# Front of a latent-attention kernel: heads 0 to 3 first, the latents ahead of heads 4 to 7, rope in three parts

## The edit

The loads of w_kc_q and W_qr come in quarters of four heads instead of halves. The first quarter, the first half of W_kr, four heads of Wq and the rope table are issued first, then batch 0's latents, then heads 4 to 7, then the rest. The products of heads 0 to 3 run to their latent queries before the first keys; those of heads 4 to 7 stand between the first eight scores, and of heads 8 to 15 some stand between later scores and the rest behind the last. Sixteen dummy products stand at the start instead of ten, and further ones, 4, 3, 8 and three times 2, in between. Rope of batch 0 is cut into tiles 0 to 4 and 5 to 8 (VectorE) and 9 to 12 (GpSimd). ScalarE's and VectorE's moves follow the new order. Some banks change hands.

```diff
 
     def loads(self, sp):
         src = self.core.src
-        sp.wait_ge(self.s_raw0, 1)
         def latents(b):
 
             sp.dma_start(self.raw[b][:, 0:KT - 1, :],
                          src["ctx"][b, 0:(KT - 1) * P, :].rearrange("(p t) d -> p t d", t=KT - 1)).then_inc(self.s_ctx_in[b], 16)
             sp.dma_start(self.raw[b][0:KLAST, KT - 1, :], src["ctx"][b, (KT - 1) * P:KEYS, :]).then_inc(self.s_ctx_in[b], 16)
-        sp.dma_start(self.wkcq[:, 0], src["wkcq"][0]).then_inc(self.s_aw[0], 16)
-        sp.dma_start(self.wqr[:, 0], src["wqr"][0]).then_inc(self.s_aw[0], 16)
-        for n in range(2):
+        def key_query(q):
+
+            sp.dma_start(self.wkcq[:, q], src["wkcq"][q]).then_inc(self.s_aw[min(q, 2)], 16)
+            sp.dma_start(self.wqr[:, q], src["wqr"][q]).then_inc(self.s_aw[min(q, 2)], 16)
+
+        def query(n):
 
             cols = slice(4 * n * DK, (4 * n + 4) * DK)
             sp.dma_start(self.wq[:, 0, :, cols], src["wq"][0][:, :, cols]).then_inc(self.s_wq[n], 16)
+        key_query(0)
         sp.dma_start(self.wkr[:, 0:4], src["wkr"][0]).then_inc(self.s_wkr[0], 16)
-        sp.dma_start(self.table[:], src["rope_table"]).then_inc(self.s_tab, 16)
+        query(0)
+        sp.dma_start(self.table[:], src["rope_table"]).then_inc(self.s_ctx_in[0], 16)
+        sp.wait_ge(self.s_raw0, 1)
         latents(0)
-        sp.dma_start(self.wkcq[:, 1], src["wkcq"][1]).then_inc(self.s_aw[1], 16)
-        sp.dma_start(self.wqr[:, 1], src["wqr"][1]).then_inc(self.s_aw[1], 16)
+        key_query(1)
+        query(1)
+        for q in (2, 3):
+            key_query(q)
         sp.dma_start(self.wkr[:, 4:8], src["wkr"][1]).then_inc(self.s_wkr[1], 16)
         sp.dma_start(self.wq[:, 1], src["wq"][1]).then_inc(self.s_wq[2], 16)
         latents(1)
...
-        b, t0, t1 = ((0, 0, 8), (0, 8, KT), (1, 0, KT))[part]
+        b, t0, t1 = ((0, 0, 5), (0, 5, 9), (0, 9, KT), (1, 0, KT))[part]
...
+        eng.wait_ge(self.s_ctx_in[b], 32 if b else 48)
+        done = self.s_prod[part // 2]
...
     def project_weights(self, pe, hg, j):
 
-        if j == 0:
-            pe.wait_ge(self.s_aw[hg], 32)
+        q, i = 2 * hg + j // 2, 2 * (j % 2)
+        if j % 2 == 0:
+            pe.wait_ge(self.s_aw[min(q, 2)], 64 if q >= 2 else 32)
         for cc in range(2):
             for k in range(2):
                 last = pe.matmul(self.bank_at[hg][64 * k:64 * k + 64, j * P:(j + 1) * P],
-                                 self.wqr[:, hg, cc, 2 * j + k, :], self.wkcq[:, hg, cc, 2 * j + k, :],
+                                 self.wqr[:, q, cc, i + k, :], self.wkcq[:, q, cc, i + k, :],
                                  start=(cc == 0), stop=(cc == 1))
-        if j == 3:
+        if j % 2:
             last.then_inc(self.s_at, 1)
 
...
 
     def weights_tensor(self, pe, norm, norm_banks):
         pe.wait_ge(self.core.s_idle, 1)
-        self.core.keep_warm(pe, self.bank_q[0], 10)
+        self.core.keep_warm(pe, self.bank_q[0], 16)
+        for j in range(2):
+            self.project_weights(pe, 0, j)
         pe.wait_ge(self.core.s_ident, 1)
         norm.tensor(pe, norm_banks)
-        for j in range(4):
-            self.project_weights(pe, 0, j)
+        self.core.keep_warm(pe, self.bank_q[0], 4)
+        self.key_weights(pe, 0, 0)
         norm.wait_out(pe)
         for i in range(4):
             self.heads_queries(pe, 0, i, norm.xT)
+        self.core.keep_warm(pe, self.psS[0], 3)
         for part in range(2):
-            self.key_weights(pe, 0, part)
+            self.latent_queries(pe, 0, part)
+        self.core.keep_warm(pe, self.psS[0], 8)
+        for j in (2, 3):
+            self.project_weights(pe, 0, j)
+        self.keys_tensor(pe, 0, 0)
+        self.key_weights(pe, 0, 1)
+
+        pe.wait_ge(self.s_ones, 2)
+        pe.wait_ge(self.s_Qlo, 1)
+        pe.wait_ge(self.s_khi, 1)
+        self.score(pe, 0, 0)
+        for i in range(2):
+            self.heads_queries(pe, 1, i, norm.xT)
+        self.keys_tensor(pe, 0, 1)
+        for i in (2, 3):
+            self.heads_queries(pe, 1, i, norm.xT)
+        self.keys_tensor(pe, 0, 2)
+        pe.wait_ge(self.s_khi, 2)
+        pe.wait_ge(self.s_t2s, 2)
+        self.score(pe, 0, 1)
+        self.keys_tensor(pe, 0, 3)
+        pe.wait_ge(self.s_khi, 3)
+        self.score(pe, 0, 2)
+        for part in range(2):
+            self.latent_queries(pe, 1, part)
+        pe.wait_ge(self.s_khi, 4)
+        for i in range(3, 16):
+            if i == 8:
+                pe.wait_ge(self.s_Qlo, 2)
+            self.score(pe, 0, i)
+            if 5 <= i < 9:
+                self.project_weights(pe, 1, i - 5)
+            elif 9 <= i < 12:
+                self.core.keep_warm(pe, self.bank_Q[1], 2)
+            elif i >= 12:
+                self.heads_queries(pe, 2, i - 12, norm.xT)
+        for part in range(2):
+            self.key_weights(pe, 1, part)
         for i in range(4):
-            self.heads_queries(pe, 1, i, norm.xT)
-        for n in range(2):
+            self.heads_queries(pe, 3, i, norm.xT)
+        for n in (2, 3):
             for part in range(2):
                 self.latent_queries(pe, n, part)
-        for g in range(4):
-            self.keys_tensor(pe, 0, g)
-
-        pe.wait_ge(self.s_ones, 2)
-        pe.wait_ge(self.s_Qlo, 2)
-        pieces = ([(self.project_weights, 1, j) for j in range(4)] + [(self.heads_queries, 2, i, norm.xT) for i in range(4)]
-                  + [(self.key_weights, 1, part) for part in range(2)] + [(self.heads_queries, 3, i, norm.xT) for i in range(4)]
-                  + [(self.latent_queries, n, part) for n in (2, 3) for part in range(2)])
-        for i in range(16):
-            if i < 4:
-                pe.wait_ge(self.s_khi, i + 1)
-            self.score(pe, 0, i)
-            step, *args = pieces[i]
-            step(pe, *args)
-        for step, *args in pieces[16:]:
-            step(pe, *args)
...
-        pe.wait_ge(self.s_rope[2 if b else g // 2], 1)
+        for part in ((0,), (0, 1), (1, 2), (2,))[g] if b == 0 else (3,):
+            pe.wait_ge(self.s_rope[part], 1)
...
     def weights_scalar(self, act, norm, norm_banks):
+        self.weights_out(act, 0)
         norm.out_scalar(act, norm_banks)
-        self.weights_out(act, 0)
+        self.key_weights_out(act, 0)
         self.queries_out(act, 0)
-        self.key_weights_out(act, 0)
+        self.queries_high(act, 0)
+        self.weights_out(act, 1)
+        self.keys_scalar(act, 0, 0)
+        self.key_weights_out(act, 1)
+        self.keys_scalar(act, 0, 1)
         self.queries_out(act, 1)
-        for n in range(2):
-            self.queries_high(act, n)
-        for g in range(4):
-            self.keys_scalar(act, 0, g)
+        self.keys_scalar(act, 0, 2)
+        self.keys_scalar(act, 0, 3)
+        self.queries_high(act, 1)
         for g in range(4):
 
             _, c0, n = self.key_round(0, g)
             act.activation(self.kraw[:, c0:c0 + n], self.bank_kt[0][g][0:64, 0:n], ACT.Copy).then_inc(self.s_kraw, 1)
-        self.weights_out(act, 1)
+        self.weights_out(act, 2, 2)
         self.queries_out(act, 2)
+        self.key_weights_out(act, 2, 2)
         self.queries_again(act, 0)
-        self.key_weights_out(act, 1)
         self.queries_out(act, 3)
         self.queries_again(act, 1)
...
         self.rope(dve, 0)
-        for n in range(2):
-            self.queries_low(dve, n)
+        self.queries_low(dve, 0)
+        self.rope(dve, 1)
...
     def vector(self, dve, link):
         for i in range(16):
             self.maximum(dve, 0, i)
+            if i == 5:
+                self.queries_low(dve, 1)
         self.negative_maxima(dve, 0)
         for n in (2, 3):
             self.queries_low(dve, n)
...
     def parts_gpsimd(self, pool):
-        self.rope(pool, 1)
-        pool.wait_ge(self.s_rope[1], 1)
+        self.rope(pool, 2)
+        pool.wait_ge(self.s_rope[2], 1)
         for g in range(4):
             _, c0, n = self.key_round(0, g)
             pool.wait_ge(self.s_kraw, g + 1)
...
                                self.KThi[0][0:64, c0:c0 + n].bitcast(F32), ALU.subtract).then_inc(self.s_klo, 1)
 
         pool.wait_ge(self.s_klo, 4)
-        self.rope(pool, 2)
+        self.rope(pool, 3)
```

More of the change, by code:

```diff
@@ L262, in __init__ @@
         self.wq = sb(first, "wq", [P, 2, HC, PAIRS * DK])
-        self.wkcq = sb(first, "wkcq", [CC, 2, 2, PAIRS, DK])
-        self.wqr = sb(first, "wqr", [CC, 2, 2, PAIRS, RR])
-        self.s_aw, self.s_ctx_in = ([sem(f"{n}{i}") for i in range(2)] for n in ("aw", "ctx_in"))
+        self.wkcq = sb(first, "wkcq", [CC, 4, 2, 4, DK])
+        self.wqr = sb(first, "wqr", [CC, 4, 2, 4, RR])
+        self.s_aw, self.s_ctx_in = [sem(f"aw{i}") for i in range(3)], [sem(f"ctx_in{i}") for i in range(2)]
         self.s_wq = [sem(f"wq{n}") for n in range(3)]
         self.s_wkr, self.s_prod = ([sem(f"{n}{i}") for i in range(2)] for n in ("wkr", "prod"))
```

(56 more changed lines are left out.)

## The program it belongs to

```python
q_hk  = (hidden_q @ Wq.T).reshape(b, s, H, K)             # K = 128
q_big = einsum('bshk,hkq->bshq', q_hk, w_kc_q)            # 192
kv_rope = kv_c * cos[None] + _rotate_half(kv_c) * sin[None]
q_r = einsum('bshq,hqr->bhsr', q_big, W_qr)               # 64
k_r = einsum('bld,hdr->bhlr', kv_rope, W_kr)
attn = softmax(einsum('bhsr,bhlr->bhsl', q_r, k_r))
ctx_c = einsum('bhsl,bld->bhsd', attn, kv_rope)
out = einsum('bhsd,hkd->bshk', ctx_c, w_kc_kv).reshape(b, s, H * K) @ Wo.T
x = x + out                                              # then five more layers
```

## Where the time went without the edit

| what | value |
|---|---|
| TensorE busy | 227.3 us, 93% of the span |
| VectorE, ScalarE, GpSimd busy | 140.6, 97.1, 128.9 us |
| granted TensorE clock, mean of the span | 0.979 on the slowest core, 0.979 to 1.000 over all |
| la_wkcq and la_wqr, each of two loads | 768 and 384 KB |
| la_wq, two loads of heads 0 to 7; la_wkr, each of two | 512 KB each; 256 KB |
| la_table; la_raw, one batch | 416 KB; 384 and 16.2 KB |

### One profiled run, no edit

One profiled execution on the slowest core, in us unless ns is written; L12 is line 12 of the kernel. 1 busy time (PEld: TensorE's weight loads), 2 busy tenths in 40 slices (PEclk: granted clock), 3 DMA queues, 4 the chain that ended last, 5 costly groups with the idle time before them and its releaser, 6 DMA issues.

```text
span 243.7 us, 5174 instructions; the slowest of 8 cores (240.6 to 243.7 us)
## 1 busy us (share of the span) xinstructions
PE 227.3 (93%) x1635; PEld 179.2 (74%) x1635; DVE 140.6 (58%) x329; ACT 97.1 (40%) x179; POOL 128.9 (53%) x121
## 2 busy tenths in 40 slices
PE   6299999999999999999888999998999999999995
PEld 2299697666776666656555999996557679999994
DVE  3306587654558565795577664543646867734432
ACT  2005637845545444431431424436502223354340
POOL 3707692569689798840675504886704200034550
PEclk9759999999999999999999999999999999999999
DMA  5999980001999993000000004779980000177000
GB/s 112 263 316 310 360 289 17 0 1 69 319 313 301 339 307 134 0 3 0 0 0 5 0 3 134 267 282 323 331 343 9 0 1 3 30 261 294 0 3 23
DMA packets 7030, 35.12 MB, mean 144 GB/s; under 512 B 1180, under 2 KB 1756, under 8 KB 4764
## 3 DMA queue, kind: packets, MB, share of 16 engines
q1 hardware_dynamic: 7004, 34.80, 43.9%
HBM read 34.66 MB, written 0.13 MB: 143 GB/s over the span
## 4 chain that ended last, share of the span: by engine, by line
PE 78%; DVE 9%; issue 5%; DMA 4%; ACT 2%; POOL 1%; DVEq 0%; SPq 0%; ACTq 0%; POOLq 0%
PE bank L1264 21%; PE bank L1290 9%; PE bank L529 8%; PE bank L477 6%; PE bank L496 4%; PE bank L502 4%; DMA la_wqr<-in_wqr 4%; PE bank L397 3%; PE bank L97 2%; PE bank L369 2%; DVE la_PS L792 2%; PE bank L467 2%; PE bank L409 2%; PE bank L556 1%; PE bank L1002 1%
## 5 line engine op out<-in xcount | busy, mean ns | idle before, releaser
L1313 POOL TENSOR_TENSOR down_low<-ring,down_high 128x1024 fp32r<-128x1024 f32 (+1 forms) x14 | 32.5, 2334 | 43.5 <-ACT down_high L1305 42.4
L747 DVE TENSOR_REDUCE la_nm<-bank 128x1 f32<-128x400 f32 x64 | 35.8, 572 | 23.1 <-PE bank L477 21.5
L1264 PE MATMUL bank<-xT,ring 128*128 128x128 f32 (+1 forms) x408 | 47.8, 275 | 0.0
L1264 PEld LDWEIGHTS bank<-xT,ring 128*128 128x128 f32 (+1 forms) x408 | 46.6, 191 | 0.1
L710 ACT ACTIVATE la_PT<-bank 128x512 f32<-128x512 f32 x48 | 26.8, 597 | 21.0 <-PE bank L502 19.3
L792 POOL TENSOR_TENSOR la_PS<-la_PS,la_PT 128x1024 f32<-128x1024 f32 x12 | 28.5, 2374 | 8.5 <-ACT la_PT L710 7.7
L477 PE MATMUL bank<-la_KThi,la_Q 128*128 128x400 f32 x64 | 23.4, 388 | 0.8 <-ACT la_KThi L697 0.5
L529 PE MATMUL bank<-la_PT,la_KV 128*64 128x256 f32 x192 | 23.8, 386 | 0.0
L97 PE MATMUL bank<-idle 128*128 128x512 bf16 x75 | 19.9, 406 | 1.9 <-DVE idle L726 1.9
L496 PE MATMUL bank<-la_Q,la_KThi 128*128 128x512 f32 (+1 forms) x52 | 21.0, 407 | 0.0
L502 PE MATMUL bank<-la_Q,la_KTlo 128*128 128x512 f32 (+1 forms) x52 | 20.5, 397 | 0.1
(11 more groups left out here) (243 smaller groups left out, 417.6 us busy)
## 6 DMA issues: line engine op xcount, KB each, us to landing
ring<-in_f_stream SPq DMA_DIRECT2D x13, 1536.0 KB, 12.3
la_wo<-in_woT SPq DMA_DIRECT2D x1, 2048.0 KB, 22.9
la_wkcq<-in_wkcq SPq DMA_DIRECT2D x2, 768.0 KB, 10.0
ring<-in_f_stream SPq DMA_DIRECT2D x1, 1152.0 KB, 7.4
la_wq<-in_wq SPq DMA_DIRECT2D x2, 512.0 KB, 10.4
la_wq<-in_wq SPq DMA_DIRECT2D x1, 1024.0 KB, 16.6
la_wqr<-in_wqr SPq DMA_DIRECT2D x2, 384.0 KB, 11.7
la_raw<-in_ctx SPq DMA_DIRECT2D x2, 384.0 KB
```

Source lines behind the costliest of these rows:

```text
L747: dve.tensor_reduce(self.nm[:, k, c:c + 1], self.psS[i % 2][:, 0:min(b, KEYS) - a], AX.X, ALU.max).then_inc(self.s_mx, 1)
L1264: last = pe.matmul(bank[g % 2][0:rows, i * P:(i + 1) * P], self.weight(g, i, k, c, rows), xT[:, c, :], start=(c == 0), stop=(c == HC - 1))
L1313: pool.tensor_tensor(self.ring.low[n % 3][:, 0:tiles, :], self.ring.down(n)[:, 0:tiles, :], self.ring.high[n % 3][:, 0:tiles, :].bitcast(F ...
```

## On the chip

Run time went up by 1.0%.

The changed kernel takes 247.05 us (median; 246.72 to 248.95 over 16 runs) against 244.70 us for the kernel before. The ratio is 1.0105, with a 95% interval of 1.0081 to 1.0129: 2.6 us slower by the ratio, 2.4 by the medians. The two differ because the medians take in every execution, also some in a slower state (up to 275.43 us for the kernel before), and the ratio leaves those out. The profiled execution took 246.98 us.

A forecast was written before the change was run, and what follows sets the result against it. TensorE was taken to set the pace until the row maxima reach the shift. Gains of 2.5 and 3.0 us against 4.2 for warming and about 2 for waits and lost overlap gave 0.7 slower, about 245.0 us; range 242.8 to 246.6.

The forecast's parts named there:

- Earlier start: First weight products (L369): with 576 instead of 1,152 KB to wait for, start at about 9.0 us instead of 11.47, 2.5 gained.
- full clock in the front: Up to about 19 us: sixteen warming products reach to about 8.3 us; the clock, 0.50 before, was to hold at full.
- The new schedule itself: Key transposes to shift: transposes start at 18.4 to 19.5 us, 20.5 us to the shift, shift at 38.9 to 40.0.
- What it was compared with: The kernel before: shift at 38.70 us, 15.1 us after the key transposes started at 23.57.
- The clock worth 3 us: Half of the L369 block and the first query block: if the clock holds, together they gain about 3 us.
- Twenty-one dummies worth 4.2 us: Warming products behind the first sixteen: at half of 0.40 us each, about 4.2 us added, few falling into real waits.
- About 2 us for waits and for the overlap lost with the maxima: TensorE up to the shift: about 2 us added for waits on evacuations and lost overlap with the maxima.
- The rest unchanged: Everything behind the shift: follows unchanged, so no time gained or lost there.

## Looking back

### Why the prediction was wrong

The main cause: the change brought the first score forward by 4.1 us (23.80 to 19.68, means of eight cores), but put so much TensorE work behind it, dummies among it, that the shift (four products that turn the row maxima and open the exponentials) came 2.5 us later (36.74 to 39.25). With the product order of before put back behind the second quarter of the weights, without the six late dummies and with the new loads kept, the kernel was at 1.0011 (0.9985 to 1.0036) of the time before instead of 1.0105. Putting owed products in place of the six dummies behind scores 9 to 11 alone brought it to 1.0047, so about 1.4 us of the 2.6 were these dummies and the tail they left. The remaining 0.9 us, 1.0047 against 1.0011, was not taken apart by a run, and the intervals of these two overlap a little; the trace offers two waits in front of scores, 0.75 and 0.65 us and the same on all eight cores, and scores that stand alone early on.

The profiled core's trace adds up in the same way. From the first key transpose to the shift took 14.9 us before and 21.1 after. Of the 6.2 us more, the products that used to stand ahead of the transposes (second query block, half of the key weights, second latent queries) are about 3.5 us, the six dummies 1.35, and waits 0.8 (1.40 against 0.63); about 0.5 us is not placed.

The forecast was 0.7 us slower, 245.0 us in a range of 242.8 to 246.6, with a chance of 0.44 for slower; it was 247.05. The direction and the place, between the key transposes and the shift, were right. Point by point:

- Earlier start (2.5 us gained) and full clock in the front: right. The first weight product moved from 10.05 to 7.69 us on the mean of the cores, and the granted clock was 1.00 where the slowest core had shown 0.50.
- The new schedule itself: nearly right. Forecast were key transposes at 18.4 to 19.5 us, 20.5 us from there to the shift, and the shift at 38.9 to 40.0. Measured on average were 18.19, 21.06 and 39.25.
- What it was compared with: this is the step that failed. The forecast set the new shift against one at 38.70 us and added the difference to a time of 244.36. The 38.70 came from the slowest core of one execution, which took 245.24 us. That core got its first weights at 11.47 us, the latest of the eight, and had the longest query block at the low clock, 3.78 us. On the other seven the shift starts at 35.4 to 37.4 us, so on the mean of the cores it is 2.5 us late and not 0.7. The time goes by the slowest core, where the loss is a little smaller: the median of the slowest core's span went from 243.1 us (19 executions) to 245.5 (17). In numbers, 0.9 of the 2.05 us between 245.0 and 247.05 is the long execution (245.24 against 244.36); 0.7 is the shift itself, at 40.13 in the chain against 39.45 in the middle of the forecast; 0.3 is the stretch behind it.
- The clock worth 3 us: wrong. It rested on TensorE being hardly idle from its first weights on, which holds on the slowest core: on four others the front of the kernel before then waits 0.45 to 2.10 us for its rotated latents. With sixteen dummies at the start of the kernel before instead of ten, the same products took 1.97 and 2.05 us instead of 3.68 and 3.78, the transposes moved by 0.2 us, and the kernel became slower, 1.0127 (1.0083 to 1.0172), since the clock then fell among the scores on seven of its cores, for longest on three. In the changed kernel TensorE waits for the second quarter of the weights instead, whose products begin at 17.16 us on the mean of the cores.
- Twenty-one dummies worth 4.2 us, few of them in real waits: wrong. Fifteen stand ahead of the second quarter of the weights, whose products start at 17.80 us on the profiled core after another 0.82 us of waiting. Without these fifteen the products began no earlier (17.25 us on the mean of the cores) and the kernel took 249.36 us, because the clock fell to 0.50. Only the six behind scores 9 to 11 cost time, 1.35 us on the chain of the profiled core.
- About 2 us for waits and for the overlap lost with the maxima: the overlap alone was worth more. VectorE was done with the maxima at 35.89 us, and TensorE had products of its own to do until the shift at 39.89, 4.0 us later.
- The rest unchanged: nearly right, 205.2 us from the shift to the end before and 205.6 to 205.7 after. The three variants of the changed kernel have the same 0.4 us more on the mean of the cores; why stays open.

Two misses, the 3 us from the clock and the cost of the early dummies, went against each other in the sum. That the forecast came as near as it did is luck in this part.

### What to carry to other kernels

Before a mark on the path is taken as "before", read it on all cores: the slowest core of one profile can be its own case, and the change may cure what only that core had. A first event brought forward was worth nothing here, as the work moved behind it grew; ask when the last event of the stage is ready and what the engine still owes then. Here fifteen dummies inside a wait for data cost nothing and held the clock, while six in slots that another engine paces cost 1.35 us; such slots should get owed work. And a front made faster ahead of the same wait only lengthened the wait here, and the clock then fell on seven of eight cores.

### What the runs showed of the hardware

The recorded clock of the first microseconds was not the one at work. In the kernel before, core 0 shows 1.00 in every stretch from 0 to 25 us, and its first block of weight products (L369) still took 3.68 us, as on core 3 at a recorded 0.50; with sixteen dummies ahead of it the same block took 1.97 on seven of the eight cores. Core 0's block, and a stretch of 2 us within it:

```profile
10.02 3.68 PE L369 MATMUL bank<-la_wkcq,la_wqr 96*64 96x128 f32 x32 [0.29 <-DMA la_wqr<-in_wqr]
```
```profile
10.00:12.00 2.00, 1.98 (x19) 1.00 1.00 310
```

The Trainium skill (TensorE: Matmul & The Clock Gate, "Seeing it yourself") warns that clock events in a trace have been seen to be unreliable; these durations agree. When the rate rose also differed from core to core: the sixteen first dummies of the changed kernel took 4.97 us on core 6 and 6.54 on core 3.

The clock can fall after the gap that precedes it. In the kernel before with sixteen dummies, core 4 was idle for 1.69 us up to 21.72, still stood at 1.00 in that stretch, and showed 0.85 and then 0.50 in the next two, while TensorE was busy again. The length of the gap alone does not decide it: core 7 of the kernel before, with ten dummies, was idle for 2.10 us at the same place and stayed at 1.00.
